# Query/key split and stacking of a post-norm decoder layer: from feature-major through DRAM to token-major on chip

### Which function is being tuned?

```python
normed = _layernorm(hidden_states, ln_w, ln_b)
q = _bitlinear(normed, Wq)      # 32 heads of 16; Wk, Wv: 8 heads of 16
k, v = ...
q, k = _rope(q), _rope(k)
scores = einsum('bgrqd,bgkd->bgrqk', qg, k) / sqrt(16)
attn = softmax(scores)
x = _layernorm(x + _bitlinear(attn @ v, Wo))
x = _layernorm(x + fake_quant(x) @ fake_quant(ctx))
x = _layernorm(x + (silu(x @ Wg) * (x @ Wu)) @ Wd)   # Wg, Wu, Wd unpacked from int4 by group
```

### Which lines change?

q and k are computed token-major, in four steps of 128 tokens (`qkv`): the tokens are the stationary side, and VectorE rotates 640 columns of PSUM by a cosine and a sine that already hold the row's scale and the square root of the two weight scales (`qk_gain`, a power taken by GpSimd). ScalarE rounds the high half, VectorE forms the low half and copies both into their second places (`dup`). Sixteen transposes of q and four of k per token tile (`qkT`) put two heads of 64 rows into one block of 128, and VectorE and ScalarE copy them out of PSUM. The products of `max` and `st` use 64 rows each, in either half of the array, and the maximum is taken off in `st` by four further products with a selector of -1. No scratch and no DMA of the maxima is left. GpSimd builds the one-hot rows by four wide operations in place of 19, ahead of the power, and no longer clears the stack. The weights are rounded before the second batch's layer norm, the scale of Wo is taken later, and the context operations of ScalarE move behind the q/k steps, eight of the sixteen behind the first maxima. The removed parts of the old steps `qk` and `rowscale` on TensorE, VectorE and ScalarE stand in the listing above.

```diff
...
-    plan = [("const", 0), ("wsum", 0), ("ln1_stats", 0), ("ln1", 0), ("xqT", 0), ("xqT", 1), ("ln1_stats", 1),
-            ("wscale", 0), ("ln1", 1)] + ctx[:3] + [("xqT", 2)] + ctx[3:4] + [("xqT", 3)] + ctx[4:10] + \
-           [("weights", 0), ("rowscale", 0), ("rowscale", 1), ("indices", 0)]
-    ctx = ctx[10:]
-    between = [("v", t) for t in range(TILES)] + [("onehots", n) for n in range(3)]
-    for b in range(B):
-        for c in (QKC - 1, *range(QKC - 1)):
-            plan += [("qk", (b, c))] + between[:1]
-            between = between[1:]
-            if (b, c) in ((1, QKC - 4), (1, QKC - 3), (1, QKC - 2)):
-                plan += [("scale_power", c - (QKC - 4))] + ctx[:1]
-                ctx = ctx[1:]
-    plan += [("qk_end", 0)]
-    plan += [("split", 0)] + ctx[:2] + [("ints", 0)]
-    ctx = ctx[2:]
+    plan = [("const", 0), ("wsum", 0), ("ln1_stats", 0), ("ln1", 0), ("trig", 0), ("xqT", 0), ("xqT", 1), ("indices", 0), ("wscale", 0),
+            ("weights", 0), ("ln1_stats", 1), ("qkv", 0), ("v", 0), ("qkv", 1), ("v", 1), ("wosum", 0), ("ln1", 1),
+            ("dup", 0), ("dup", 1), ("qkT", 0), ("qkT", 1), ("xqT", 2), ("xqT", 3), ("qkv", 2), ("v", 2), ("qkv", 3), ("v", 3),
+            ("wo", 0)] + [("onehots", n) for n in range(3)] + ctx[:4] + [("dup", 2), ("dup", 3), ("qkT", 2), ("qkT", 3)] + ctx[4:8] + \
+           [("scale_power", n) for n in range(3)] + [("split", 0), ("ints", 0)]
+    ctx = ctx[8:]
...
-        qk_stack = sb("qk_stack", [P, B, HEADS + KV, S], FP16)
+        q_stack = sb("q_stack", [P, B, QB_BLOCKS, S], FP16)
+        k_stack = sb("k_stack", [P, B, K_BLOCKS, S], FP16)
+        sel = sb("sel", [P, REP, P], FP16)
...
+        turn = down_rest[:, :, :].rearrange("p a n -> p (a n)")
+        rot = [turn[:, n * QK:(n + 1) * QK] for n in range(2)]
+        turned = [turn[:, (2 + n) * QK:(3 + n) * QK] for n in range(2)]
+        halves = [turn[:, (4 + 2 * n) * QK:(6 + 2 * n) * QK].bitcast(FP16).rearrange("p (k a d) -> p k a d", a=4, d=DH)
+                  for n in range(2)]
...
+        mhalf = sb("mhalf", [P, TPB, P], FP16)
+        mparts = mhalf[:, :, :].rearrange("p q (e x) -> p q e x", e=2)[:, :, :, 0:2 * REP].rearrange(
+            "p q e (r a) -> p q e r a", a=2)
...
-            halves = 0
+            sp.dma_start(rowcode[:, :, :], cst[:, CST_CODE:CST_SEL]).then_inc(in_s, 16)
             for kind, i in plan:
-                if kind == "qk":
-                    b, c = i
-                    halves += 1
-                    sp.wait_ge(halves_ready, halves)
-                    n = 2 if c == QKC - 1 else 1
-                    sp.dma_start(scratch[b, c:c + n].rearrange("c p a t -> p c (a t)"),
-                                 qk_halves[b][:, c:c + n, :, :].rearrange("p c a t -> p c (a t)")).then_inc(scratch_ready, 16)
-                    if halves % QKC == 0:
-                        sp.wait_ge(scratch_ready, 16 * halves)
-                        for r, a, kc in ((0, 0, QKC - 1), (1, 0, QKC), (2, 1, QKC), (3, 1, QKC - 1)):
-                            dst = qk_stack[DH * r:DH * (r + 1), b, :, :]
-                            src = scratch[b, :, :, a, :].rearrange("c (j d) t -> d (c j) t", d=DH)
-                            sp.dma_start(dst[:, 0:HEADS, :], src[:, 0:HEADS, :]).then_inc(stack_ready[b], 16)
-                            sp.dma_start(dst[:, HEADS:, :], src[:, kc * KV:(kc + 1) * KV, :]).then_inc(stack_ready[b], 16)
...
-                if kind == "maxT":
-                    s = i
-                    sp.wait_ge(abank_done, taken["maxT", s, s])
-                    b, h0 = s // SETS, SET * (s % SETS)
-                    for a in range(2):
-                        sp.dma_start(qk_stack[4 * DH + a:4 * DH + a + 1, b, h0:h0 + SET, :],
-                                     maxT[SET * a:SET * (a + 1), s % 2, :]).then_inc(m_stacked[s % 2], 16)
...
+                if kind == "qkv":
+                    t = i
+                    pe.wait_ge(w_ready, 1)
+                    pe.wait_ge(abank_done, taken["xqT", t, t])
+                    a = pairs.fill(pe)
+                    for kc in range(DC):
+                        x_cols = rowT[:, kc, t * P:(t + 1) * P]
+                        pe.matmul(st_bank[:, 2 * a, :], x_cols, w_q[:, kc, WQ:WK], start=(kc == 0), stop=(kc == DC - 1))
+                        last = pe.matmul(st_bank[:, 2 * a + 1, 0:WV - WK], x_cols, w_q[:, kc, WK:WV],
+                                         start=(kc == 0), stop=(kc == DC - 1))
+                    last.then_inc(pair_full, 1)
...
+                if kind == "qkT":
+                    t = i
+                    pe.wait_ge(dup_ready, 2 * (t + 1))
                     k = ring.fill(pe, bank_free)
+                    both = halves[t % 2]
+                    dst = dve_bank[k][:, :].bitcast(FP16)
+                    for n in range(K_BLOCKS):
+                        src = both[:, HEADS + 2 * n:HEADS + 2 * n + 2, :, :].rearrange("p k a d -> p (k a d)")
+                        last = pe.transpose(dst[:, n * P:(n + 1) * P], src, identh[:, :])
                     last.then_inc(bank_full, 1)
+                    a = pairs.fill(pe)
+                    dst = st_bank[:, 2 * a:2 * a + 2, :].rearrange("p a n -> p (a n)").bitcast(FP16)
+                    for n in range(QB_BLOCKS):
+                        src = both[:, 2 * n:2 * n + 2, :, :].rearrange("p k a d -> p (k a d)")
+                        last = pe.transpose(dst[:, n * P:(n + 1) * P], src, identh[:, :])
+                    last.then_inc(pair_full, 1)
...
+                    half, r0 = pair % 2, REP * j + 2 * (pair // 2)
+                    rows = slice(64 * half, 64 * half + 64)
                     for e in range(2):
-                        h = h0 + 2 * pair + e
-                        last = pe.matmul(dve_bank[k][:, e * S:(e + 1) * S], qk_stack[:, b, h, q * P:(q + 1) * P],
-                                         qk_stack[:, b, HEADS + h // REP, :], start=True, stop=True)
+                        last = pe.matmul(dve_bank[k][:, e * S:(e + 1) * S], q_stack[rows, b, r0 + e, q * P:(q + 1) * P],
+                                         k_stack[rows, b, j, :], start=True, stop=True)
...
                     a = pairs.fill(pe)
+                    r0 = 2 * part
                     for e in range(2):
-                        h = h0 + 2 * (2 * part + e)
-                        last = pe.matmul(st_bank[:, 2 * a + e, :], qk_stack[:, b, HEADS + h // REP, kc * P:(kc + 1) * P],
-                                         qk_stack[:, b, h:h + 2, :], start=True, stop=True)
+                        rows = slice(64 * e, 64 * e + 64)
+                        pe.matmul(st_bank[:, 2 * a + e, :], k_stack[rows, b, j, kc * P:(kc + 1) * P],
+                                  q_stack[rows, b, REP * j + r0:REP * j + r0 + 2, :], start=True, stop=False)
+                    for r in range(2):
+                        for e in range(2):
+                            rows = slice(64 * e, 64 * e + 64)
+                            last = pe.matmul(st_bank[:, 2 * a + e, r * S:(r + 1) * S], sel[rows, r0 + r, :], maxT[rows, s % 4, :],
+                                             start=False, stop=(r == 1))
...
+                if kind == "qkv":
+                    t = i
+                    pairs.take()
+                    act.wait_ge(turned_ready, t + 1)
+                    if t >= 2:
+                        act.wait_ge(qk_stacked, t - 1)
+                    act.activation(halves[t % 2][:, :, 0, :], turned[t % 2].rearrange("p (k d) -> p k d", d=DH),
+                                   ACT.Copy).then_inc(high_ready, 1)
+                if kind == "qkT":
+                    t = i
+                    a = pairs.take(act)
+                    act.activation(q_stack[:, t // TPB, 0:QB_BLOCKS // 2, (t % TPB) * P:(t % TPB + 1) * P],
+                                   st_bank[:, 2 * a, :].bitcast(FP16).rearrange("p (k t) -> p k t", t=P),
+                                   ACT.Copy).then_inc(q_stacked, 1)
...
+                if kind == "wscale":
+                    pool.wait_ge(fold_ready, 1)
+                    pool.tensor_tensor(qk_gain, qk_fold, half_pos, ALU.pow).then_inc(gain_ready, 1)
+                    pool.wait_ge(gain_ready, 1)
...
-                    for k in range(19):
-                        done(pool.tensor_scalar(onehotT[:, k, :], rowcode[:, 0 if k < DC else 1 if k < 2 * DC else 2, :],
-                                                f[:, 0, k:k + 1], None, ALU.is_equal))
+                    for m, (c0, c1) in enumerate(((0, DC), (DC, 2 * DC), (2 * DC, 19))):
+                        done(pool.tensor_tensor(onehotT[:, c0:c1, :], rowcode[:, m, :].unsqueeze(1).to_broadcast([P, c1 - c0, P]),
+                                                f[:, 0, c0:c1].unsqueeze(2).to_broadcast([P, c1 - c0, P]), ALU.subtract))
+                    done(pool.tensor_scalar(onehotT, onehotT, 0.0, None, ALU.is_equal))
```

(134 more changed lines are left out.)

179 lines of the change are left out of this document (55 added, 124 removed).

### What does the profiler show before the change?

One profiled execution on the slowest core, in us unless ns is written; L12 is line 12 of the kernel. 1 busy time (PEld: TensorE's weight loads), 2 busy tenths in 40 slices (PEclk: granted clock), 3 DMA queues, 4 the chain that ended last, 5 costly groups with the idle time before them and its releaser, 6 DMA issues.

```text
span 330.5 us, 3989 instructions
## 1 busy us (share of the span) xinstructions
PE 224.0 (68%) x1322; PEld 124.8 (38%) x1322; DVE 203.3 (62%) x473; ACT 158.4 (48%) x253; POOL 78.6 (24%) x81
## 2 busy tenths in 40 slices
PE   0013664057666675676584639999789989999992
PEld 0012453011222222232222226666566436889440
DVE  1999779279398878988765853445356365333133
ACT  1689655941489794877528435564333202111000
POOL 1169897360044442532011100000001010000000
PEclk9999999555599999999876968999899999999997
DMA  7940749999000000000000000000000000000000
GB/s 245 396 190 0 276 150 82 93 149 92 1 2 2 0 1 2 1 2 1 0 2 1 0 2 2 2 0 3 0 0 2 0 33 0 34 2 0 0 32 32
DMA packets 10932, 15.13 MB, mean 46 GB/s; under 512 B 1441, under 2 KB 8513, under 8 KB 10401
## 3 DMA queue, kind: packets, MB, share of 16 engines
q1 hardware_dynamic: 10912, 14.89, 20.5%
HBM read 12.20 MB, written 2.62 MB: 45 GB/s over the span
## 4 chain that ended last, share of the span: by engine, by line
PE 46%; DVE 28%; DMA 9%; issue 7%; ACT 5%; POOL 2%; SPq 2%; DVEq 0%; POOLq 0%; ACTq 0%
PE dve_bank L700 18%; PE dve_bank L721 6%; DMA qk_stack<-qk_scratch 4%; DVE mrow L1152 4%; PE pv_bank L721 4%; DVE region_a L1176 3%; PE pv_bank L636 3%; PE dve_bank L578 3%; DVE mhalf L1159 3%; DVE stats L976 2%; DMA qk_stack<-maxT 2%; PE st_bank L608 2%; POOL rstd L911 2%; PE dve_bank L533 2%; PE dve_bank L660 2%
## 5 line engine op out<-in xcount | busy, mean ns | idle before, releaser
L700 PE MATMUL dve_bank<-tern,w_gu 128*128 128x256 f16 (+1 forms) x528 | 61.8, 279 | 0.7 <-DVEq L1258 0.5
L1152 DVE TENSOR_REDUCE mrow<-dve_bank 128x2 f32<-128x512 f32 x64 | 42.9, 688 | 24.7 <-PE dve_bank L578 22.6
L700 PEld LDWEIGHTS dve_bank<-tern,w_gu 128*128 128x128 f16 (+1 forms) x528 | 53.2, 103 | 11.0 <-DVEq L1258 1.5
L911 POOL TENSOR_TENSOR rstd<-mv,small 128x1 f32<-128x1 f32 x16 | 9.2, 577 | 177.5 <-DVE mv L979 177.0
L578 PE MATMUL dve_bank<-qk_stack 128*128 128x256 f16 x128 | 28.4, 321 | 23.9 <-DMA qk_stack<-qk_scratch 10.5
L843 ACT ACTIVATE probs<-st_bank 128x1024 f32<-128x1024 f32 x32 | 32.6, 1018 | 21.3 <-PE st_bank L622 21.1
L918 POOL TENSOR_TENSOR w_gu<-region_a,w_gu 128x512 f16<-128x512 f32 (+1 forms) x24 | 26.6, 1109 | 60.6 <-ACT w_gu L830 60.6
L886 ACT ACTIVATE trig<-dve_bank,small 128x256 f32<-128x256 f32 (+1 forms) x22 | 10.4, 472 | 43.6 <-PE dve_bank L700 43.6
L507 PE MATMUL act_bank<-ident,tmp 128*128 128x128 bf16 x48 | 6.1, 267 | 34.3 <-DVE tmp L1070 24.2
L1254 DVE SCALAR_TENSOR_TENSOR trig<-trig,dve_bank 128x256 f32<-128x256 f32 (+1 forms) x22 | 9.2, 420 | 31.7 <-ACT trig L886 31.5
L578 PEld LDWEIGHTS dve_bank<-qk_stack 128*128 128x128 f16 x128 | 10.6, 105 | 42.3 <-DVE mrow L1152 15.9
(11 more groups left out here) (164 smaller groups left out, 381.4 us busy)
## 6 DMA issues: line engine op xcount, KB each, us to landing
w_gu<-ctx SPq DMA_DIRECT2D x2, 1024.0 KB, 11.2
qk_stack<-qk_scratch SPq DMA_DIRECT2D x8, 256.0 KB, 8.9
region_a<-wT SPq DMA_DIRECT2D x1, 1536.0 KB, 8.2
state<-x SPq DMA_DIRECT2D x2, 512.0 KB, 6.4
region_a<-woT SPq DMA_DIRECT2D x1, 1024.0 KB, 11.0
out<-state SPq DMA_DIRECT2D x4, 256.0 KB, 2.0
packed_down<-qd SPq DMA_DIRECT2D x1, 768.0 KB, 7.6
w_gu<-qg SPq DMA_DIRECT2D x1, 688.0 KB, 5.0
```

What stands on the lines that cost most here:

```text
L700: last = pe.matmul(dve_bank[k][0:w, m * S:(m + 1) * S], lhs, rhs[:, c, tokens], start=(c == 0 and n == 0), stop=(c == DC - 1 and n == 2))
L1152: dve.tensor_reduce(mrow[:, q, 0, 2 * pair:2 * pair + 2], dve_bank[k][:, :].rearrange("p (e k) -> p e k", e=2), AX.X, ALU.max).then_inc(ba ...
```

### How fast was the old version?

| what | value |
|---|---|
| time, median of 3 | 332.71 us (331.85 to 334.78) |
| span of the profiled execution | 330.5 us |
| PE busy | 224.0 us (68%) |
| VectorE (DVE) busy | 203.3 us (62%) |
| ScalarE (ACT) busy | 158.4 us (48%) |
| GpSimd (POOL) busy | 78.6 us (24%) |
| chain that ended last | PE 46%, DVE 28%, DMA 9%, issue 7%, ACT 5%, POOL 2% |

### What was predicted before the run?

The prediction took VectorE's front end up to the first `max` product as the bound: that product comes 14 us later, some 1 to 2 us come back by the first `st`, so about 13 us slower; 345 us, range 335 to 353.

### Did it help?

The edit cost 8.5% of the run time.

The changed kernel took 361.36 us (359.8 to 363.25) against 333.75 us (331.85 to 336.03) of the kernel before: a ratio of 1.0845, 95% interval 1.0773 to 1.0918. The profiled execution took 363.25 us, 1.9 above the median; the spans of the two traces differ by 30.9 us where the medians differ by 27.6.

A forecast was written before the change was run, and what follows sets the result against it.

The forecast's parts named there:

- the removed DMA wait: Front end: VectorE was busy 26 us and idle 13 from 28.24 to 67.24; its work there is not shorter than the wait.
- The size of the stretch from the weights to the first product for the maxima: Front end: about 50 us with the round trips left, for the old 39.
- 42 us busy and 8 idle: VectorE between weights and first `max` product: 42 us busy, about 50 us with the round trips left.
- The rotations, halves and copies of q and k: VectorE's added work: four rotations of about 2.7 us, four `dup` of 2.2, four `qkT` of 1.8, or 27 us.
- The gain: Start of the stretch: VectorE waits for `qk_gain`, behind GpSimd's one-hot rows; it comes at about 31 us, not before 28.
- 2 ns a column: GpSimd's one-hot rows ahead of the gain: from about 20 us, 2,432 columns twice at up to 2 ns.
- 14 was forecast: First `max` product: moves to about 81 us, 14 later.
- some 1 to 2 us come back by the first `st`, and the slots behind it run as before: After the first `max`: without the DMA of the maxima 1 to 2 us return, later slots unchanged; about 13 us slower overall.

### Why was the prediction wrong?

The direction was right (slower), the size was not: 345 us with a range of 335 to 353 was forecast, and 361.4 came.

**The main cause.** The kernel is 27.6 us slower, and most of that is there by the first scores: in the traces, whose spans differ by 30.9 us, the first maximum is reduced 18.1 us later and the first exponential stands 21.4 us later (107.5 us, before at 86.1). VectorE's chain up to them lost the wait for the DMA and gained others: it stands behind GpSimd from 21 to 33 us, because the power of one column that it needs (the gain) is taken after GpSimd's one-hot rows; its own work is some 4 us longer, and ScalarE holds the first exponential 3 us longer. That such a delay is paid in the total, the runs show. With GpSimd's gain taken ahead of its one-hot rows the first reduction came 5.4 us earlier and the kernel took 355.8 us, 5.6 us less; with GpSimd's wide compare replaced by a clear as well the first reduction came 10.6 us earlier and the kernel took 352.6 us, 8.8 us less than the changed kernel. Moving the context operations alone gave 354.8 us. The other part of the 30.9 us, 9.5 us between the first and the last `pv` step, is the subject of the slots below, and its cause is in part open.

**What held, and what held by luck.** The forecast put the removed DMA wait against VectorE's work and found the work longer. With the q/k steps of the second batch left out, and eight context operations moved earlier, the first reduction came 9.1 us earlier and the kernel took 9.0 us less, so that work does lie on the path. The size of the stretch from the weights to the first product for the maxima came right, 49.6 us for some 50, but by two errors that cancel: the forecast had 42 us busy and 8 idle, and it was 36.1 busy and 13.4 idle. The rotations, halves and copies of q and k, put at 27 us, took some 21; the round trips took more. The removed wait won nothing: up to the first reduction VectorE's idle time was 13.5 us before and is 13.8 after.

**What was mis-sized.** The gain was put at about 31 us, and the stretch counted from there; the gain came at 33.2 and the weights at 34.05. GpSimd's compare on 2,432 columns took 6.38 us, where 2 ns a column gave 4.9, and two clears of 0.67 us stood between it and the gain. So the first product for the maxima came 16.4 us later where 14 was forecast. Its reduction came 18.1 us later, because VectorE was still at the scales of the FFN.

**The step that failed** is the last one: "some 1 to 2 us come back by the first `st`, and the slots behind it run as before". (An `st` step multiplies the transposed scores; the slots between them are filled with the unpacking of the weights.) Nothing came back: from the first reduction to the first `st` it took 17.2 us in both kernels. With the DMA gone VectorE was held there by GpSimd's subtraction for the scales, which had run during the DMA wait before (63.29 us): a cast of eight columns took 2.74 us, where it took 1.17 before. And from the first `st` to the last `pv` it took 163.9 us for 150.6, 13.3 us more where the forecast had nothing. The first 3.2 us of these are the first exponential, which stood behind the eight context operations on ScalarE that are now behind the first maxima; that they had moved stood in the change and was not priced there.

**The slots.** From the first to the eighth `pv` the profiled execution took 65.8 us for 59.0. Of these 6.8 us VectorE is busy for 3.4 (54.7 for 51.2) and idle for 3.4 (11.2 for 7.8). One cause that offered itself is that the four selector products lengthen a slot: leaving them out gained nothing, the kernel took 365.6 us. The other is that the unpacking of the weights collides with GpSimd's low halves: it took 0.78 us a time for 0.50, which is real in this trace and covers VectorE's busier part, but without the selector products it took 0.62 and the slots were still longer, 67.9 us. What goes along with the rest is TensorE's granted clock. Where the unpacking took 0.62 to 0.65 us, the stretch was 61.6 us at 0.97 (gain taken first), 61.7 at 0.97 (score products issued twice), 65.2 at 0.91 (gain first and the compare replaced) and 67.9 at 0.78 (no selector products), with VectorE idle for 8.5, 8.6, 12.2 and 15.2 us. That the clock is the cause is not shown. Each figure is one execution, a longer slot could itself leave TensorE idler, and 0.97 came with the score products issued twice as well as without any added product, so that the run meant as the test does not decide; its total, 359.9 us, is not clear of the changed kernel's interval. How much of the 27.6 us belongs to the clock stays open. The page "TensorE: Matmul & The Clock Gate" of the Trainium skill (section "What's actually happening") says that the throttled state is the default and that activity releases it; the trace agrees in direction where products were left out, with 0.78 for 0.90, and no run here shows it for products added.

What stays open besides: about 7 us of the delay up to the first reduction are left with gain and compare out of the way (75.3 us for 67.9), and from the eighth to the last `pv` every kernel after the change took 84.2 to 85.7 us, where it was 81.9 before. No kernel was run that takes these apart.

### What carries over to other kernels?

When a wait for a DMA is removed, price what the engines did during it: here GpSimd's subtraction for the scales and three of ScalarE's context operations ran in that wait for nothing, and afterwards such work stood in the way. Look for the one small result that a long chain needs (here a power of one column) and put its producer ahead of bulk work on the same engine. Between two engines that hold each other up, wide operations look worse than narrow ones: beside the old kernel's 19 compares of 0.9 us VectorE's operations on two SBUF tiles took 0.41 to 0.50 us (0.40 to 0.42 once they had ended), and beside the one of 6.4 us an add waited 4.7 us. No run changed the width alone.

### What did the runs show of the hardware?

- VectorE and GpSimd hold each other by whole instructions, depending on operands. With the gain taken first, the add of two SBUF tiles took 5.35 us in place of 0.69, up to the end of GpSimd's compare of 6.38 us, while multiplications out of PSUM kept their 0.8 us. With GpSimd's compare turned into a clear the add was back at 0.69 us. The page "SBUF — State Buffer" of the Trainium skill (section "Who interferes with whom") states that a VectorE instruction with two SBUF inputs contends with a GpSimd one that reads SBUF, and not with one that only writes it; the trace agrees, with these 5.35 and 0.69 us. Operations with one SBUF input were held too: in the changed kernel a cast of eight columns took 2.74 us beside GpSimd's subtraction of 2.78 us, and 0.17 us later on. It goes the other way as well: with the gain taken first, two small GpSimd operations took 2.26 us beside VectorE's rounding of the weights, and 0.62 us in the changed kernel.
- Products of 64 rows in the two halves of the array ran at the same time: two of 512 columns took 0.38 us, and two of 128 rows 0.59. Lines of the changed kernel's timeline, in a slot at the full clock:

```profile
141.98 0.38 PE L623 MATMUL st_bank<-q_stack,k_stack 64*128 64x512 f16 x2
142.19 0.39 PE L628 MATMUL st_bank<-maxT,sel 64*128 64x256 f16 x4
```

  and of the kernel before:

```profile
109.11 0.59 PE L622 MATMUL st_bank<-qk_stack 128*128 128x512 f16 x2
```

  Two products and four selector products end 0.60 us after the first began, where two products of 128 rows took 0.59: the selector products cost no time there.
- With the four selector products of each `st` step left out, the stretch from the first to the eighth `pv` was longer, 67.9 us for 65.8, at a granted clock of 0.78 for 0.90, and so was the kernel: 364.7 to 366.7 us for 359.8 to 363.3.
